# Last layer's cross-attention on eight cores: scores taken from 32 rows of the array, values in 32-column blocks, smaller masks

## The chip, the cores and the metric

The kernel runs on the 8 cores of one Trainium2 chip, the same program on each. A core has a matrix engine (TensorE, PE in the profile, with its weight loads as PEld), a vector engine (VectorE, DVE), a scalar engine (ScalarE, ACT), a general engine (GpSimd, POOL) and queues that issue transfers (SyncE, SP). The metric is the device time of the slowest core in microseconds (us).

## The reference, cut to what matters

Four layers of gated cross-attention and feed-forward run over x (32 sequences of 128 tokens, width 128) with a context of 77 tokens per sequence. The change touches the attention of the last layer alone:

```python
def _split_heads(x):                      # 16 heads of 8 columns
    ...
query = _split_heads(q @ Wq + bq)         # q = layernorm(x), 128 tokens
key_ = _split_heads(k @ Wk + bk)          # k = v = ctx_1024, 77 tokens
value = _split_heads(v @ Wv + bv)
logits = jnp.einsum('bhqd,bhkd->bhqk', query, key_) / jnp.sqrt(...)
weights = jax.nn.softmax(logits, axis=-1)
attn = jnp.einsum('bhqk,bhkd->bhqd', weights, value)
concat = attn.transpose(0, 2, 1, 3).reshape(q.shape[0], -1, EMBED_DIM)
return concat @ Wo + bo
...
x = x + jnp.tanh(g_xattn[3]) * _L3_xattn_ref(_layernorm(x, axis=-1), ctx_1024, ctx_1024, ...)
x = x + jnp.tanh(g_ffn[3]) * _L3_ffn_ref(_layernorm(x, axis=-1), ...)   # 8 experts, top 2
```

## The kernel before, in words

Each core owns 4 sequences. After a first layer that looks at all 32, the layers run one after the other on the core's own four, and the last one is: attention of sequences 0 to 3 (steps `i` of two sequences, `u` = 0 or 1), then the feed-forward layer, which keeps TensorE busy to the end. Nothing schedules this by costs: every engine's queue is written out by hand, and semaphores (`s_ps`, `p`, `s_sub`, `pn`, `pt_ps`, `pt_act`, `oT_ps`, ...) tie them together. The functions are called `cross` on each engine.

The work on one sequence of 128 queries, in the order in which it flows:

- **Scores** (TensorE, `scores`). The query matrix `qT` has the 16 heads of 8 rows on its 128 rows. GpSimd (`keys`, L2801) makes `kM`: the keys once per head, with all rows but the head's own put to zero by `hmask`, 16 x 77 = 1232 columns. So the contraction over 128 rows gives one head's scores in each block of 77 columns. Four heads fill a bank of PSUM (308 columns), and there are four banks, one matrix product each. Products 0 and 1 raise `s_ps` once, products 2 and 3 again.
- **Softmax.** VectorE (`less_max`) takes the maxima of banks 0 and 1 (L2132), of banks 2 and 3 (L2132), forms `nmx` (L2137) and writes banks 2 and 3 less their maxima to SBUF (L2139). ScalarE takes the exponentials of banks 0 and 1 head by head (L864, two groups of four) and those of the other half at once (L871). VectorE sums them (`sums`, L2144) and divides (`over_sum`, L2148 and L2151, into `PN`).
- **Turning.** The 1232 (head, token) pairs are padded to 1280 and turned in 10 chunks of 128 columns (`turn_probs`, L1255), in groups of 4, 4 and 2; ScalarE copies each group to `PT` (`turned_out`, L835).
- **Values** (TensorE, `attend`). GpSimd (`values`, L2806) makes `vblk`, 10 chunks of 128 pairs x 128 columns, in which each pair has its value in its head's 8 columns and zeros elsewhere (`hseg`). Ten products of 128 rows x 128 columns accumulate the output `oT` in one quarter of a bank.
- **Output** (L838 on ScalarE), `project` (TensorE) and the update of `x` (L2156, VectorE).

TensorE's queue of this stage, from `l2f.wait_end(e, "h1")` on, in short:

```text
scores of sequences 0 and 1; tokens and queries of sequences 2 and 3
for s = 0 to 3:  scores of s + 2, if there is one; turn_probs3 of s (3 groups);
                 attend3 of s (3 groups); project3 of s
```

so the scores of sequence s + 2 stand ahead of the turning of sequence s, and behind the projection of s - 1. On ScalarE the exponentials of s + 2 stand between `turned_out` and `outputs` of s; on VectorE `less_max` of s + 2 stands ahead of the sums of s + 1. The four masks of keys and four of values are GpSimd's; those of sequences 2 and 3 wait until the scores (the attend) of sequences 0 and 1 have read the buffer.

In float32 each product is two matmul instructions in the trace, called passes below; a transpose is one.

Of the kernel before, what the change touches and what calls it, by code (L numbers as in the profile page):

```python
# [13 lines left out]
ALU = mybir.AluOpType  # L14
# [50 lines left out]
PAIRS = NH * NT  # L65
NPC = -(-PAIRS // P)
KGROUP = 5
assert KGROUP * NT <= 512
# [84 lines left out]
def build(nc, A, out):  # L153
    with ExitStack() as ctx:
# [9 lines left out]
        ones = sb("ones", [P, P])  # L164
        hmask = sb("hmask", [P, NH])
        hmask2 = sb("hmask2", [P, HG])
# [187 lines left out]
        def carve_l0x(*shapes):  # L354
# [14 lines left out]

        S, PT, kM, qT, vblk, kall, vc, vst, PN = carve(  # L370
            (2, NPC * P), (2, NPC, P), (2, NH, NT), (2, P), (2, NPC, P), (OWN, NT), (NPC, OWN, HD), (NH, OWN, HD), (2, NPC * P), end=FFN_AT)

# [876 lines left out]
        def _(e):  # L1249
# [24 lines left out]
            def cross(s, w, steps):  # L1274
# [8 lines left out]
                def scores(i, u, k):  # L1283
                    s.wait(e, "qT", i, u + 1)
                    s.wait(e, "kM", i, u + 1)
                    for b in (2 * k, 2 * k + 1):
                        if k == 0:
                            s.wait(e, "p", i, 3 * u + b + 1 - 3)
                        else:
                            s.wait(e, "s_sub", i, u)  # L1290
                        m = mm(ps[:, b, 0:4 * NT], qT[:, u, :], kM[:, u, 4 * b:4 * b + 4, :].rearrange("p h t -> p (h t)"))
                    m.then_inc(s["s_ps"], 1)

                def turn_probs(i, u, g):
                    s.wait(e, "pn", i, u + 1)
                    s.wait(e, "pt_act", i, 3 * u + g + 1 - 3)
                    if g == 2:

                        s.wait_end(e, "qT")
                    for j in range(min(4, NPC - 4 * g)):  # L1300
                        m = turn(turned_group(g)[:, j * P:(j + 1) * P], PN[:, u, (4 * g + j) * P:(4 * g + j + 1) * P])
                    m.then_inc(s["pt_ps"], 1)

                def attend(i, u, g):
# [4 lines left out]
                    for j in range(4 * g, min(4 * g + 4, NPC)):  # L1309
                        m = mm(quarter(6, 0), vblk[:, u, j, :], PT[:, u, j, :], j == 0, j == NPC - 1)  # L1310
                    if g == 2:
# [1485 lines left out]
        def _(e):  # L2797
            def cross(s, col, steps):
                def keys(i, u):
                    s.wait(e, "s_ps", i - 1, 2 * (u + 1))  # L2800
                    e.tensor_tensor(kM[:, u], over(kall[:, bt(i, u), :], 1, NH), over(hmask[:, :], 2, NT), ALU.mult)\  # L2801
                        .then_inc(s["kM"], 1)

                def values(i, u):
                    s.wait(e, "oT_ps", i - 1, u + 1)
                    e.tensor_tensor(vblk[:, u].rearrange("p c (h d) -> p c h d", h=NH), over(vc[:, :, bt(i, u), :], 2, NH),  # L2806
                                    over(hseg[:, :, :], 3, HD), ALU.mult).then_inc(s["vb"], 1)

# [274 lines left out]
```

## Time and profile before

| | us |
|---|---|
| median of 3 runs | 607.41 (606.17 to 607.76) |
| the profiled execution, its own time | 608.04 |
| its span on the slowest core (core 7) | 606.2 |
| spans of the 8 cores | 601.8 to 606.2 |
| TensorE busy | 530.5 (88%) |
| VectorE / ScalarE / GpSimd busy | 385.6 / 285.6 / 195.6 |
| the stage of the change on core 7: from the last products of the layer before, which stand right ahead of the scores, to the first expert product of the last layer | 502.10 to 542.35 |

The span runs from a core's first to its last instruction. Busy times are shares of that span and don't say who waits for whom. The granted clock of TensorE is given as a share of 2.4 GHz (0.50 is 1.2 GHz). Times in rows are microseconds from the span's start.

### The profile page before, as it was taken

How to read it: one execution, taken by the hardware profiler on the slowest of the kernel's cores; microseconds unless marked ns; L12 is line 12 of the kernel's file. 1: busy time of each engine (PE TensorE's matmuls, PEld its weight loads, DVE VectorE, ACT ScalarE, POOL GpSimd, SP SyncE). 2: the span in 40 equal slices, each digit the busy share in tenths (PEclk: the TensorE clock that was granted, in tenths of full speed). 3: DMA queues.
4: the chain of work that ended last, by engine and by line, in shares of the span. 5: the costliest groups of instructions: out<-in, count | busy, mean ns of one | idle time of the engine just before them, and what ended most of it. 6: DMA issues, size and time to landing. Idle time of an engine off the chain costs nothing.

```text
span 606.2 us, 13066 instructions; the slowest of 8 cores (601.8 to 606.2 us)
## 1 busy us (share of the span) xinstructions
PE 530.5 (88%) x4737; PEld 416.3 (69%) x4737; DVE 385.6 (64%) x1193; ACT 285.6 (47%) x679; POOL 195.6 (32%) x311
## 2 busy tenths in 40 slices
PE   2699999999995687999799779989889996899898
PEld 1477777777773576985588656656567783789897
DVE  6569898899864873569643427776665746762311
ACT  2257777777772353465522242333251224454443
POOL 7446656656321120101830132743010264220000
PEclk9769999999996797999969998999998998899999
DMA  7852434344220353362000080000000000000000
GB/s 142 221 134 71 119 82 115 100 116 114 69 83 22 110 164 102 89 210 53 1 1 2 2 275 3 1 1 1 1 2 7 5 1 1 2 1 1 0 10 10
DMA packets 41225, 37.03 MB, mean 61 GB/s; under 512 B 7997, under 2 KB 34053, under 8 KB 41066
## 3 DMA queue, kind: packets, MB, share of 16 engines
q1 hardware_dynamic: 40730, 35.89, 21.6%
q8 instruction: 39, 0.64, 0.5%
q10 hardware_dynamic: 432, 0.30, 0.2%
q14 instruction: 24, 0.20, 0.1%
HBM read 25.68 MB, written 0.26 MB: 43 GB/s over the span
## 4 chain that ended last, share of the span: by engine, by line
PE 73%; DVE 11%; ACT 8%; issue 4%; SPq 1%; DMA 1%; POOL 1%; DVEq 0%; ACTq 0%; POOLq 0%
PE ps L1251 68%; PE ps L1255 5%; ACT arena L835 3%; DVE arena L445 1%; DVE arena L2436 1%; ACT arena L864 1%; DMA arena<-arena 1%; SPq L466 1%; DVE arena L2596 1%; DVE smx L2598 1%; SPq L754 1%; ACT arena L1030 1%; DVE arena L2527 0%; DVE arena L2535 0%; DVE arena L2244 0%
## 5 line engine op out<-in xcount | busy, mean ns | idle before, releaser
L1251 PE MATMUL ps<-arena 77*32 77x128 f32 (+12 forms) x3420 | 372.2, 295 | 15.6 <-POOL arena L2958 2.6
L1251 PEld LDWEIGHTS ps<-arena 77*32 77x32 f32 (+8 forms) x3420 | 285.6, 149 | 71.1 <-issue 28.6
L835 ACT ACTIVATE arena<-ps 128x128 f32<-128x128 f32 (+6 forms) x207 | 71.6, 373 | 66.7 <-PE ps L1251 40.2
L913 ACT ACTIVATE arena<-ps 77x512 f32<-77x512 f32 x128 | 75.2, 592 | 35.0 <-PE ps L1251 33.7
L1255 PE MATMUL ps<-eye,arena 128*128 128x128 f32 (+3 forms) x302 | 57.5, 290 | 16.1 <-DVE arena L445 6.4
L1255 PEld LDWEIGHTS ps<-eye,arena 128*128 128x128 f32 (+3 forms) x302 | 35.1, 144 | 38.3 <-issue 27.5
L2207 DVE TENSOR_REDUCE smx<-ps 128x6 f32<-128x462 f32 (+1 forms) x96 | 52.1, 572 | 6.2 <-PE ps L1251 5.4
L1232 ACT ACTIVATE arena<-ps,b 128x256 f32<-128x256 f32 x64 | 26.9, 471 | 25.4 <-PE ps L1251 25.0
L451 POOL TENSOR_TENSOR veps<-mv,eps 128x2 f32<-128x2 f32 (+1 forms) x12 | 2.3, 194 | 110.7 <-DVE mv L439 110.7
L2120 DVE SCALAR_TENSOR_TENSOR x<-ps,comb,x 128x128 f32<-128x128 f32 x32 | 9.7, 346 | 35.6 <-PE ps L1251 35.5
L2596 DVE TENSOR_TENSOR arena<-ps,arena 128x384 f32<-128x384 f32 x24 | 13.4, 558 | 24.7 <-PE ps L1251 24.5
L1251 PE MATMUL ps<-arena,x 77*32 77x128 f32 (+2 forms) x272 | 25.3, 298 | 3.6 <-ACT arena L1030 1.7
L1140 ACT ACTIVATE arena<-arena 128x384 f32<-128x384 f32 x24 | 12.6, 525 | 33.6 <-DVE arena L2600 33.6
L1251 PE MATMUL ps<-arena,w0x 128*128 128x256 f32 (+2 forms) x46 | 19.7, 520 | 8.5 <-DMA b<-b_dram 4.4
L1251 PE MATMUL ps<-w0x,arena 128*77 128x128 f32 (+1 forms) x128 | 25.1, 311 | 2.0 <-ACT arena L835 0.4
L1251 PEld LDWEIGHTS ps<-arena,x 128*128 128x128 f32 (+1 forms) x272 | 21.9, 162 | 6.5 <-issue 3.4
L1251 PE MATMUL ps<-hTall,arena 128*128 128x256 f32 x96 | 24.9, 392 | 0.9 <-ACT hTall L1058 0.9
L1130 ACT ACTIVATE arena<-ps 128x336 f32<-128x336 f32 (+1 forms) x40 | 12.3, 352 | 27.3 <-PE ps L1255 27.0
L1251 PEld LDWEIGHTS ps<-w0x,arena 128*77 128x77 f32 (+1 forms) x128 | 17.4, 176 | 10.0 <-ACT arena L835 7.3
L2931 POOL TENSOR_TENSOR arena<-band,kern 128x768 f32<-128x768 f32 x12 | 18.2, 1514 | 15.6 <-PE ps L1251 14.9
L1172 ACT ACTIVATE arena<-ps 128x512 f32<-128x512 f32 (+1 forms) x16 | 8.7, 542 | 27.4 <-PE ps L1251 27.4
L838 ACT ACTIVATE arena<-ps,b 128x256 f32<-128x256 f32 (+3 forms) x37 | 15.4, 461 | 12.6 <-PE ps L1251 12.6
(283 smaller groups left out, 744.4 us busy)
## 6 DMA issues: line engine op xcount, KB each, us to landing
arena<-arena SPq DMA_DIRECT2D x96, 64.0 KB, 2.5
arena<-arena SPq DMA_DIRECT2D x66, 48.1 KB
arena<-w_dram SPq DMA_DIRECT2D x8, 256.0 KB, 3.7
arena<-w_dram SPq DMA_DIRECT2D x1, 2048.0 KB, 10.8
x<-x_dram SPq DMA_DIRECT2D x3, 512.0 KB, 4.5
arena<-c_shift_dram SPq DMA_DIRECT2D x3, 385.0 KB, 9.9
arena<-bfly_up_dram SPq DMA_DIRECT2D x4, 256.0 KB, 2.8
arena<-wkv_dram SPq DMA_DIRECT2D x4, 256.0 KB, 3.5
```

The lines of the kernel that those rows point to most:

```text
L835: e.activation(out_, in_, ACT.Copy).then_inc(s[name], 1)
L838: e.activation(out_, in_, ACT.Identity, bias=bias).then_inc(s[name], 1)
L913: e.activation(PT0[0:NT, b % 2, 4 * k:4 * k + 4, :].rearrange("p h q -> p (h q)"), ps[0:NT, st_bank(b, k), :], ACT.Exp, scale=HD ** -0.5). ...
L1130: a = e.activation(dst, src, ACT.Copy)
L1140: e.activation(m, m, ACT.Exp, scale=HD ** -0.5).then_inc(l2x["p"], 1)
L1232: a = e.activation(h1_3[:, n % 2, c, :], ps[:, 2 * (n % 2) + b, (c % 2) * 2 * P:(c % 2 + 1) * 2 * P], ACT.Relu, bias=b1_3[:, n, c:c + 1])
L1251: return e.matmul(o_, lhsT, rhs, start=start, stop=stop)
L1255: return e.transpose(o_, in_, eye[0:n, 0:n])
L2120: e.scalar_tensor_tensor(x[:, bt(i, u), :], slot(u), weight(u), x[:, bt(i, u), :], ALU.mult, ALU.add)\
L2207: e.tensor_reduce(smx0[:, b % 2, 2 * p0:2 * p1], ps[:, k, 0:(p1 - p0) * 2 * NT].rearrange("p (h t) -> p h t", t=NT), AX.X, ALU.max)\
L2596: e.tensor_tensor(m, chunk(2 + c % 2), negm[:, block:block + CH, :], ALU.add).then_inc(s["biased"], 1)
L2931: t(e.tensor_tensor(tap3[:, r].rearrange("p (g j) t -> p g j t", g=NG), over(over(band[:, r, :], 1, 3), 1, NG), over(kernels[:, bt(i, u), ...
```

## The change

The arithmetic stays; zeros that were multiplied and added before are left out.

- **Scores.** Bank b holds heads 4b to 4b + 3, whose rows in `qT` are 32b to 32b + 31. Each product now contracts only these 32 rows. The mask needs to tell apart only the four heads within a bank, so `kM` has 4 x 77 = 308 columns in place of 1232, and `hmask` 4 columns. The four products use four different row groups of the array and four banks.
- **Values.** 308 consecutive pairs belong to the four heads whose outputs fill 32 columns. Each chunk of 128 pairs is multiplied only with the 32-column blocks that it has values for: 13 blocks (`VBLOCKS`) in place of 10 full ones. A block's output goes to its 32 partitions, so the blocks stand on four column groups of the array. GpSimd makes these 416 columns with four instructions per sequence in place of one of 1280.
- **Order of the chunks.** `TURN_ORDER` = (0, 3, 5, 8, 1, 4, 6, 9, 2, 7) turns one chunk of each column group first.
- A filler (`KEPT`) keeps the buffers behind at their places. No wait is added or removed.

```diff
+GROUP_PAIRS = PAIRS // 4
+GROUP_CHUNKS = tuple((g * GROUP_PAIRS // P, ((g + 1) * GROUP_PAIRS - 1) // P + 1) for g in range(4))
+VBLOCKS = tuple((g, c) for g, (c0, c1) in enumerate(GROUP_CHUNKS) for c in range(c0, c1))
+TURN_ORDER = (0, 3, 5, 8, 1, 4, 6, 9, 2, 7)
...
-                        m = mm(ps[:, b, 0:4 * NT], qT[:, u, :], kM[:, u, 4 * b:4 * b + 4, :].rearrange("p h t -> p (h t)"))
+                        rows = slice(32 * b, 32 * (b + 1))
+                        m = mm(ps[:, b, 0:4 * NT], qT[rows, u, :], kM[rows, u].rearrange("p h t -> p (h t)"))
...
-                    for j in range(min(4, NPC - 4 * g)):
-                        m = turn(turned_group(g)[:, j * P:(j + 1) * P], PN[:, u, (4 * g + j) * P:(4 * g + j + 1) * P])
+                    for j, c in enumerate(TURN_ORDER[4 * g:4 * g + 4]):
+                        m = turn(turned_group(g)[:, j * P:(j + 1) * P], PN[:, u, c * P:(c + 1) * P])
...
-                        m = mm(quarter(6, 0), vblk[:, u, j, :], PT[:, u, j, :], j == 0, j == NPC - 1)
+                        for k, (t, c) in enumerate(VBLOCKS):
+                            if c == TURN_ORDER[j]:
+                                m = mm(quarter(6, 0)[32 * t:32 * (t + 1)], vblk[:, u, k, :], PT[:, u, j, :],
+                                       g == 0, j >= NPC - 2)
...
-                    e.tensor_tensor(kM[:, u], over(kall[:, bt(i, u), :], 1, NH), over(hmask[:, :], 2, NT), ALU.mult)\
+                    e.tensor_tensor(kM[:, u], over(kall[:, bt(i, u), :], 1, 4), over(hmask[:, :], 2, NT), ALU.mult)\
...
-                    e.tensor_tensor(vblk[:, u].rearrange("p c (h d) -> p c h d", h=NH), over(vc[:, :, bt(i, u), :], 2, NH),
-                                    over(hseg[:, :, :], 3, HD), ALU.mult).then_inc(s["vb"], 1)
+                    k = 0
+                    for g, (c0, c1) in enumerate(GROUP_CHUNKS):
+                        v = e.tensor_tensor(vblk[:, u, k:k + c1 - c0, :].rearrange("p c (h d) -> p c h d", h=4),
+                                            over(vc[:, c0:c1, bt(i, u), :], 2, 4), over(hseg[:, c0:c1, 4 * g:4 * g + 4], 3, HD), ALU.mult)
+                        k += c1 - c0
+                    v.then_inc(s["vb"], 1)
```

TensorE's queue around sequences 0 and 1, before. A row is an operation, output from inputs, the output's partitions x columns, and how many in a row; `eye,arena` are the transposes of the probabilities, `128x308` the scores, `w3x,oT` the projection.

```order
L1251 MATMUL ps<-arena 128x308 x4
L1255 MATMUL ps<-eye,arena 128x128 x10
L1251 MATMUL ps<-arena 128x128 x10
L1251 MATMUL ps<-w3x,oT 128x128
L1251 MATMUL ps<-arena 128x308 x4
```

The same place now (all line numbers of this part of the file are 5 higher):

```order
L1256 MATMUL ps<-arena 128x308 x4
L1260 MATMUL ps<-eye,arena 128x128 x10
L1256 MATMUL ps<-arena 32x128 x13
L1256 MATMUL ps<-w3x,oT 128x128
L1256 MATMUL ps<-arena 128x308 x4
```

Nothing changes its place: 10 products with 128 output partitions became 13 with 32, and the score products look the same here, since the rows show the output and not the 32 rows of contraction.

GpSimd's queue at the end of the program, from the masks of sequences 0 and 1 on, before (`hmask` the keys, `hseg` the values):

```order
L2801 TENSOR_TENSOR arena<-arena,hmask 128x1232
L2806 TENSOR_TENSOR arena<-arena,hseg 128x1280
L2801 TENSOR_TENSOR arena<-arena,hmask 128x1232
L2806 TENSOR_TENSOR arena<-arena,hseg 128x1280
L451 TENSOR_TENSOR veps<-mv,eps 128x2
```

and now:

```order
L2810 TENSOR_TENSOR arena<-arena,hmask 128x308
L2817 TENSOR_TENSOR arena<-arena,hseg 128x96 x2
L2817 TENSOR_TENSOR arena<-arena,hseg 128x128
L2817 TENSOR_TENSOR arena<-arena,hseg 128x96
L2810 TENSOR_TENSOR arena<-arena,hmask 128x308
```

One instruction of values per sequence became four, and every mask is shorter; the order is the same.

## Rows read from the trace of the kernel before

**Rows 1.** The page: span, and the shares of the chain that ended last.

```profile
span 606.2 us, 13066 instructions; the slowest of 8 cores (601.8 to 606.2 us)
PE 73%; DVE 11%; ACT 8%; issue 4%; SPq 1%; DMA 1%; POOL 1%; DVEq 0%; ACTq 0%; POOLq 0%
```

**Rows 2.** The chain in order of time, core 7: start, us, what.

```profile
511.20 0.80 DVE smx L2132
512.00 1.55 DVE nmx L2137
...
521.56 1.36 ACT arena L835 x3
522.92 1.73 ACT arena L864 x8
524.65 0.60 ACT arena L871
```

**Rows 3.** Timeline of TensorE, core 7: start, us, operation, form, count, idle before.

```profile
502.10 2.79 PE L1251 MATMUL ps<-arena 128*128 128x128 f32 x12 [0.74 <-DVE arena L2658]
...
516.48 4.31 PE L1251 MATMUL ps<-arena 128*128 128x308 f32 x8
...
522.30 2.47 PE L1251 MATMUL ps<-arena 128*128 128x128 f32 x20
...
525.57 0.49 PE L1251 MATMUL ps<-w3x,oT 128*128 128x128 f32 x2 [0.79 <-ACT oT L838]
525.89 2.24 PE L1251 MATMUL ps<-arena 128*128 128x308 f32 x8
527.97 1.25 PE L1255 MATMUL ps<-eye,arena 128*128 128x128 f32 x10
...
542.35 2.97 PE L1251 MATMUL ps<-arena 128*128 128x256 f32 x13
```

**Rows 4.** Stretches of core 7: length, PE, PEld, DVE, ACT, POOL busy; clock; DMA.

```profile
516.00:518.00 2.00, 2.00 (x5) 1.50 (x6) 1.42 (x1) 0.81 (x2) 0.00 (x0) 0.50 0.00 0
23.00:39.00 16.00, 14.44 (x105) 10.72 (x105) 12.02 (x28) 6.21 (x14) 8.93 (x17) 0.50 0.81 198
```

**Rows 5.** Timelines of VectorE and GpSimd, core 7, as Rows 3.

```profile
505.64 0.16 DVE L2137 TENSOR_SCALAR nmx<-smx 128x8 f32<-128x8 f32 x1
511.92 1.62 DVE L2137 TENSOR_SCALAR nmx<-smx 128x8 f32<-128x8 f32 x1
528.17 0.80 DVE L2132 TENSOR_REDUCE smx<-ps 128x8 f32<-128x616 f32 x1 [0.24 <-PE ps L1251]
531.54 1.44 DVE L2151 TENSOR_TENSOR arena<-arena,rden 128x1232 f32<-128x1232 f32 x1
533.13 0.35 DVE L2156 SCALAR_TENSOR_TENSOR x<-ps,tg,x 128x128 f32<-128x128 f32 x1 [0.15 <-PE ps L1251]
...
507.15 0.72 POOL L498 TENSOR_TENSOR x<-x,gb 128x256 f32<-128x256 f32 x1 [2.01 <-DVE hn L445]
511.25 2.27 POOL L2801 TENSOR_TENSOR arena<-arena,hmask 128x1232 f32<-128x1232 f32 x1 [1.17 <-PE ps L1251]
```

**Rows 6.** Timeline of TensorE in the third layer: products on parts of the array.

```profile
385.34 0.94 PE L1251 MATMUL ps<-arena 64*128 64x128 f32 x12
389.43 0.64 PE L1251 MATMUL ps<-arena,vaug 128*32 128x128 f32 x16 [0.62 <-ACT arena L1130]
390.00 0.38 PE L1251 MATMUL ps<-hT,w2x 128*128 128x128 f32 x1
...
451.49 1.08 PE L1251 MATMUL ps<-arena,vaug 128*32 128x128 f32 x32
```

**Rows 7.** Core 2: its span, and TensorE's timeline at the stage's start and end.

```profile
core 2: 605.5 us, clock 0.945
...
502.72 2.53 PE L1251 MATMUL ps<-arena 128*128 128x128 f32 x11 [0.74 <-DVE arena L2658]
...
541.66 2.54 PE L1251 MATMUL ps<-arena 128*128 128x256 f32 x11
```

More of the change, by code:

```diff
@@ L164, in build @@
         ones = sb("ones", [P, P])
-        hmask = sb("hmask", [P, NH])
+        hmask = sb("hmask", [P, 4])
         hmask2 = sb("hmask2", [P, HG])
@@ L368, in build @@
         ctxall = wA[:, 4096:4096 + NB * NT].rearrange("p (b t) -> p b t", t=NT)
-        S, PT, kM, qT, vblk, kall, vc, vst, PN = carve(
-            (2, NPC * P), (2, NPC, P), (2, NH, NT), (2, P), (2, NPC, P), (OWN, NT), (NPC, OWN, HD), (NH, OWN, HD), (2, NPC * P), end=FFN_AT)
+        KEPT = (2 * (NH - 4) * NT + 2 * (NPC * P - 32 * len(VBLOCKS)),)
+        S, PT, kM, qT, vblk, _, kall, vc, vst, PN = carve(
+            (2, NPC * P), (2, NPC, P), (2, 4, NT), (2, P), (2, len(VBLOCKS), 32), KEPT, (OWN, NT), (NPC, OWN, HD), (NH, OWN, HD), (2, NPC * P), end=FFN_AT)
         PR, SEL, TIE, RNK, G0, GT, EQ, h1_0, y_0, tri, cur, cnt, need, top, PRT, SELT, thr_b = carve(
@@ L3032 @@
         "before": np.zeros(NB, np.float32), "gates": row("g_xattn", "g_ffn"),
-        "c_eye": np.eye(P, dtype=np.float32), "c_hmask": (heads[:, None] == np.arange(NH)[None, :]).astype(np.float32),
+        "c_eye": np.eye(P, dtype=np.float32), "c_hmask": (heads[:, None] % 4 == np.arange(4)[None, :]).astype(np.float32),
         "c_hmask2": (heads[:, None] % HG == np.arange(HG)[None, :]).astype(np.float32),
```

## The prediction

> **What bounds the kernel now.** I read the page first: 606.2 us of span, and 73% of the chain that ended last is TensorE [rows 1]. That is an average over many stages, so I went to the stage of the change, 502.10 to 542.35 on core 7 [rows 3], and followed the chain there in order of time. It doesn't stay on TensorE: it is TensorE, then a maximum and `nmx` on VectorE, later ScalarE for 1.36 + 1.73 + 0.60 us, and TensorE again [rows 2]. It is a ring through three engines, once round per sequence, in which every part waits for the part before. So a shorter part counts where it is on the ring, and until another engine becomes the ring's floor. Two more things stand in the rows. The clock: TensorE runs at 1.2 GHz (0.50) in 516 to 518 [rows 4]; the scores of sequence 2 took 4.31 us, those of sequence 3, at 2.4 GHz, 2.24 us [rows 3]. And GpSimd: `nmx` of 8 columns took 0.16 us once and 1.62 us the second time, from 511.92 to 513.54, and the key mask on GpSimd ran from 511.25 to 513.52 [rows 5]: VectorE stood until that mask was done. After 542.35 the expert products keep TensorE busy to the end, and nothing of theirs changes, so what the stage gains, the kernel gains.
>
> **The change part by part**, at 2.4 GHz first.
>
> *Scores.* Now 8 passes one after another: 2.24 us, of which about 0.17 is the last one's way out, so 0.26 per pass [rows 3]. Four row groups of 32 don't occur before. The nearest row has two groups of 64, each with a bank of its own: 12 passes of 128 columns in 0.94 us. Full-size passes of 128 columns take 2.47 us for 20 [rows 3], 0.115 each; 12 would be 1.4 + 0.17. Two groups so take half the time, up to a start of 0.1. Bounds for the block of four scores: nothing gained (2.24), two at a time (4 x 0.26 + 0.17 = 1.2), all four at once (2 x 0.26 + 0.17 = 0.7). I take 0.7, since the column groups (next) show four at once.
>
> *Values.* Now 20 passes, 2.47 us [rows 3]. The third layer has the same thing as the change, 128 rows x 32 columns on four column groups: 16 passes in 0.64, 32 in 1.08 us [rows 6], 0.0275 per pass more. 26 passes: 0.64 + 10 x 0.0275 = 0.92 us. Mostly they no longer wait for each other but for ScalarE's copies: the last 8 passes end about 0.45 after the third copy.
>
> *Turning* keeps its 10 transposes, 1.25 us; *project* its 0.49 [rows 3]. The order of the chunks costs nothing.
>
> *Key masks.* 256 columns take 0.72, 1232 take 2.27 us [rows 5], 1.6 ns a column: 308 columns are 0.80. The mask that held `nmx` then ends before VectorE gets there, and the 1.46 us are gone. *Value masks.* On the same line 96 columns are 0.47 and 128 are 0.52, so four instructions are 1.9 us. Nothing waits for them: they start when the attend of s is done and are wanted by that of s + 2, more than 5 us later. If that cover went they would cost 1.9, less than a mask before. The first two sequences' masks lie under the layer before.
>
> The Trainium skill (SBUF — State Buffer, Who interferes with whom) states that a VectorE instruction in the mode that uses both port pairs and a GpSimd instruction exclude each other for a whole instruction. The trace agrees at 513.52 and 513.54; by it a shorter mask could hold `nmx` for 0.8 us at most.
>
> *The ring replayed at 2.4 GHz*, core 7, from these durations. The scores of 0 end 1.5 us earlier but VectorE gets to the second maximum only 0.14 us earlier, as it is busy with the layer before. So the exponentials of 0 start at about 505.6. The scores of 1 wait for these as now and end at 508.1 (511.2 now). `nmx` of 1 ends at 509.8 (513.54). The exponentials and queries follow as now, and the scores of 2 end at 513.2 (520.8). Now VectorE is late: `PN` of 0 ends at 513.7, turning 0 runs to 515, ScalarE does its 1.36 + 1.73 + 0.60 to 518.3, output and projection make 519.2, and the scores of 3 end at 519.75 (528.1). `PN` of 2 ends at 525.3 (532.98) and of 3 at 529.5. From here VectorE is the floor. Its share per sequence is: a first maximum, then from the second maximum at 528.17 to the end of `PN` at 532.98 with no gap over 0.3, 4.8 us, and the update, 0.35 [rows 5]; with 0.8 for the first maximum, 5.95 us. Turning 3 starts at 529.5, its third copy ends at 531.7, the values at 532.2, output and projection bring the first expert product to 533.2. So 542.35 would become 533.2, 9.15 us less.
>
> *The lower clock comes off that.* TensorE will be less busy than now in the stage, so I don't expect the stretches at 0.50 to vanish. The transposes (1.25, or 2.5 at half) and the scores (0.7 or 1.2) are on the ring. Replayed at 0.50 all through, the same queue ends at 539.3, 6.1 us later. I take a third of this, 2.0 us: the stage then lasts 33.1 us, ends at 535.2 on core 7 and gains 7.15. Core 2, the second slowest with 605.5, needs 38.94 us from 502.72 to 541.66 for what takes core 7 40.25 [rows 3, 7], so it gains only 5.8 if it also comes to 33.1. Then core 2 is the slowest: 605.5 - 5.8 = 599.7, against 606.2 before, a gain of 6.5.
>
> *Sum.* The profiled execution had 608.04 of its own time at 606.2 of span; less 6.5 gives 601.5. Its own time is 0.63 above the median of the runs, 607.41, so the median becomes **600.9 us**.
>
> **A rule that speaks against it.** In the row of 16 passes on column groups, these end at 390.07 by the trace, and full-size products begin at 390.00 [rows 6]; I see no stop where the kind of product changes. The Trainium skill (TensorEngine Tiling (Array Packing), Key Properties) states that changing the tiling mode drains TensorE. What that would cost here is the fourth rival.
>
> **The rivals.**
>
> 1. *The scores don't overlap* (chance 0.12). Speaks for it: no row has four row groups, and each product is two passes that follow each other. Against: the row of two groups. Only the values' and the masks' gain stays. The blocks of sequences 2 and 3 are on the ring, with 1.5 us each at 2.4 GHz, 3.1 at 1.2. As the other engines hide part of them, 3.5 to 4.5 of the 6.5 us is lost: 604.9.
> 2. *The clock falls and stays* (slower; 0.05). For it: in 23 to 39 the clock was 0.50 for 16 us although TensorE was busy for 14.44 of them [rows 4]. Place: the whole stage and the first expert products. Price: the stage then ends at 539.3, a gain of 3.1; each us of expert products at 0.50 gives back 0.5. Above 6.2 us the gain is gone, above 10 the kernel is slower than can be told from no change (0.3% is about what a measurement of this kernel can tell). With 16 us it is 3.1 - 8 = -4.9: 612.3. Against: dense full-size products follow, 30 us without a gap.
> 3. *The clock takes back most* (0.06): as 2, with 3 to 8 us of the experts: 606 to 607.5, no change to tell.
> 4. *Drains* (0.10). Seven blocks on parts of the array, entered and left, are 14 changes. With 0.2 us each 2.8 us are lost: 603.7; it would take 0.46 each to make up for the gain, and the seam at 390.00 allows 0.1.
> 5. *The change doesn't do it since the stage isn't the bound*: excluded by the chain, which has no other path through it.
>
> **How the numbers follow.** The forecast has 0.67. Its own range is 598.9 to 602.9: the lower clock between none (2 us better) and two thirds of the stage (2 worse). With rivals 1 and 4 the range is **598.2 to 605.0**. Faster by over 0.3%, under 605.6: 0.67 + 0.10 + 0.10 of rival 1 = 0.87; within 0.3%: the rest of rival 1 and rival 3, 0.08; slower: 0.05.
>
> **What the profile after would show.** Right: a block of scores in 0.7 us at 2.4 GHz and 1.2 to 1.3 at 1.2 GHz; the values' passes ending about 0.45 after ScalarE's third copy; no `nmx` over 0.3; key masks of 0.8; the first expert product 31 to 34 us after 502.10's counterpart (40.25 now); VectorE with hardly a gap between its second maximum and `PN`; spans of cores nearer to each other. Wrong: scores at 1.2 us or more at 2.4 GHz (two at a time, or none), gaps of 0.1 and more ahead of each change of kind, 0.50 after the first expert product, or VectorE and ScalarE instructions that last longer than now.

## The result, and the profile after

The changed kernel takes 601.1 us (median of 20 runs), the kernel before 607.83 us on the same chip (20 runs). The ratio is 0.9896, with a 95% interval of 0.9877 to 0.9916: faster by 1.0%. The ratio leaves out the executions in which the cores of a die ran at a lower clock and longer; the two medians count all 20. Forecast were 600.9 us and a gain of 6.5 us.

The profiled execution had 607.35 us of its own time, more than most of its runs, and its slowest core is core 4. The list of the cores' spans shows what that is:

```profile
core 2: 593.7 us, clock 0.959
...
core 4: 605.5 us, clock 0.929
...
core 7: 593.3 us, clock 0.948
```

Core 4 begins the stage at 508.2 us, the others between 495.7 and 502.5; in the profile before the eight cores began it between 498.8 and 503.3. What core 4 lost, it lost ahead of the change. So I compare the stage itself. From here on "the stage" runs from TensorE's first pass of scores to its first expert product, read in TensorE's timeline of each core (0.55 us less than the forecast's measure before the change, 0.65 after, since the row at its start also holds four other passes). From there to the end it is 63.8 us on every core, before and after.

| stage, us | core 0 | 1 | 2 | 3 | 4 | 5 | 6 | 7 | mean |
|---|---|---|---|---|---|---|---|---|---|
| before | 38.61 | 39.71 | 38.39 | 39.74 | 38.50 | 38.35 | 39.71 | 39.70 | 39.09 |
| after | 33.19 | 32.56 | 32.29 | 32.47 | 33.54 | 32.14 | 33.10 | 32.16 | 32.68 |

That is 5.0 to 7.5 us by core, 6.4 in the mean. The page's chain, whose TensorE share was 73% [rows 1]:

```profile
PE 67%; DVE 14%; ACT 7%; issue 5%; DMA 2%; SPq 2%; POOL 1%; ACTq 1%; DVEq 0%; POOLq 0%
```

TensorE's timeline on core 7, which answers to [rows 3] (start, us, form, count, idle before):

```profile
496.72 1.44 PE L1256 MATMUL ps<-arena 128*128 128x128 f32 x12 [0.74 <-DVE arena L2667]
...
508.16 1.41 PE L1256 MATMUL ps<-arena 32*128 32x308 f32 x8
...
514.80 0.49 PE L1256 MATMUL ps<-w3x,oT 128*128 128x128 f32 x2 [2.00 <-ACT oT L843]
515.22 0.80 PE L1256 MATMUL ps<-arena 32*128 32x308 f32 x8
515.95 1.31 PE L1260 MATMUL ps<-eye,arena 128*128 128x128 f32 x10
517.38 1.25 PE L1256 MATMUL ps<-arena 128*32 128x128 f32 x26
520.63 0.49 PE L1256 MATMUL ps<-w3x,oT 128*128 128x128 f32 x2 [2.00 <-ACT oT L843]
521.62 2.40 PE L1260 MATMUL ps<-eye,arena 128*128 128x128 f32 x10 [0.50 <-DVE arena L2160]
...
529.52 2.75 PE L1256 MATMUL ps<-arena 128*128 128x256 f32 x12
```

The scores of sequence 2 are 1.41 us where they were 4.31, those of sequence 3 0.80 where they were 2.24; the values are 1.25 where they were 2.47. The first expert product comes 32.80 us after the stage's first row (40.25 before). The new thing is in the brackets: TensorE now waits 2.00 us for `oT` and 0.50 us for `PN`.

VectorE on core 7, which answers to [rows 5]:

```profile
504.93 0.16 DVE L2146 TENSOR_SCALAR nmx<-smx 128x8 f32<-128x8 f32 x1
...
515.32 0.35 DVE L2165 SCALAR_TENSOR_TENSOR x<-ps,tg,x 128x128 f32<-128x128 f32 x1
516.05 1.51 DVE L2141 TENSOR_REDUCE smx<-ps 128x8 f32<-128x616 f32 x2 [0.38 <-PE ps L1256]
...
520.12 1.44 DVE L2160 TENSOR_TENSOR arena<-arena,rden 128x1232 f32<-128x1232 f32 x1
521.48 0.35 DVE L2165 SCALAR_TENSOR_TENSOR x<-ps,tg,x 128x128 f32<-128x128 f32 x1
...
524.28 1.44 DVE L2160 TENSOR_TENSOR arena<-arena,rden 128x1232 f32<-128x1232 f32 x1
```

From 509.60 to 525.7 the largest pause of VectorE is the 0.38 us here: on this core it is the floor now. On cores 0, 4 and 6, where the clock was at half for 17.1 us, it still pauses for up to 0.75, 0.98 and 0.72 us. `nmx` takes 0.16 us in all 32 instances of the eight cores (the second took 1.62 us on four cores before and 2.03 us on the other four).

GpSimd and ScalarE on core 7:

```profile
503.66 0.70 POOL L2810 TENSOR_TENSOR arena<-arena,hmask 128x308 f32<-128x308 f32 x1 [0.77 <-PE ps L1256]
512.89 2.53 POOL L2817 TENSOR_TENSOR arena<-arena,hseg 128x96 f32<-128x96 f32 x4 [8.53 <-PE ps L1256]
518.73 1.33 POOL L2817 TENSOR_TENSOR arena<-arena,hseg 128x96 f32<-128x96 f32 x4 [3.31 <-PE ps L1256]
```

```profile
516.64 1.36 ACT L840 ACTIVATE arena<-ps 128x512 f32<-128x512 f32 x3 [1.90 <-PE ps L1260]
```

ScalarE's third copy ends at 518.00, the values at 518.63. The last view is the granted clock on core 7 (length, then PE, PEld, DVE, ACT, POOL busy, clock, DMA), which answers to [rows 4]:

```profile
508.00:510.00 2.00, 2.00 (x13) 1.02 (x12) 1.42 (x2) 0.37 (x1) 0.00 (x0) 0.50 0.00 0
...
500.00:530.00 30.00, 21.29 (x191) 14.76 (x192) 23.44 (x42) 18.14 (x59) 6.84 (x13) 0.77 0.01 2
...
530.00:560.00 30.00, 28.42 (x192) 26.22 (x191) 11.36 (x47) 14.87 (x38) 0.89 (x2) 1.00 0.00 1
```

TensorE was at 1.2 GHz for 13.7 or 17.1 us of the stage, by core; before it was 6.8 or 10.2 us. From the first expert product to the last microseconds of the span it is at 2.4 GHz.

### The profile page after: what moved, and what is told of

It reads as the page before. It is cut to its first block, busy times and chain, and to the rows that moved or that the text cites. A ratio compares the mean times of both kernels' runs of the same rounds, so it can differ in the third digit from the quotient of the medians.

```text
span 605.5 us, 13126 instructions; the slowest of 8 cores (592.1 to 605.5 us)
## 1 busy us (share of the span) xinstructions
PE 525.1 (87%) x4761; PEld 409.8 (68%) x4761; DVE 385.0 (64%) x1193; ACT 286.1 (47%) x679; POOL 186.0 (31%) x323
## 3 DMA queue, kind: packets, MB, share of 16 engines
q1 hardware_dynamic: 40730, 35.89, 22.2%
## 4 chain that ended last, share of the span: by engine, by line
PE 67%; DVE 14%; ACT 7%; issue 5%; DMA 2%; SPq 2%; POOL 1%; ACTq 1%; DVEq 0%; POOLq 0%
PE ps L1256 61%; PE ps L1260 6%; ACT arena L840 3%; DMA arena<-arena 2%; DVE x L2498 1%; DVE arena L2445 1%; SPq L759 1%; ACT arena L869 1%; DVE arena L450 1%; DVE arena L2531 1%; DVE arena L2337 1%; ACTq L471 1%; DVE arena L2605 1%; DVE smx L2607 1%; DMA x<-x_dram 1%
## 5 line engine op out<-in xcount | busy, mean ns | idle before, releaser
L1256 PE MATMUL ps<-arena 77*32 77x128 f32 (+12 forms) x3444 | 358.6, 296 | 19.1 <-ACT arena L869 3.1
L1256 PEld LDWEIGHTS ps<-arena 77*32 77x32 f32 (+9 forms) x3444 | 273.1, 147 | 73.8 <-issue 30.0
L1260 PE MATMUL ps<-eye,arena 128*128 128x128 f32 (+3 forms) x302 | 61.8, 308 | 16.2 <-DVE arena L450 5.8
L1260 PEld LDWEIGHTS ps<-eye,arena 128*128 128x128 f32 (+3 forms) x302 | 38.0, 154 | 40.1 <-issue 28.1
L1256 PE MATMUL ps<-arena,x 77*32 77x128 f32 (+2 forms) x272 | 26.8, 303 | 3.7 <-ACT arena L1035 1.7
L1256 PEld LDWEIGHTS ps<-arena,x 128*128 128x128 f32 (+1 forms) x272 | 23.3, 168 | 6.7 <-issue 3.8
L2239 DVE RECIPROCAL rden<-ps 128x16 f32<-128x16 f32 x32 | 8.2, 255 | 20.1 <-PE ps L1260 19.8
```

The source lines that it names most:

```text
L1256: return e.matmul(o_, lhsT, rhs, start=start, stop=stop)
L1260: return e.transpose(o_, in_, eye[0:n, 0:n])
```

## The experiments

Twelve kernels. The table gives the stage (mean of the eight cores, and from the shortest to the longest), the time in it with the clock at half, and the timed ratio to the kernel before. The experiments ran on three further chips, each with the kernel before timed beside them on the same chip; each stage is read from one profiled execution.

| kernel | stage, us | at half clock, us | ratio, 95% interval |
|---|---|---|---|
| before | 39.09 (38.35 to 39.74) | 6.8 to 10.2 | 1 |
| changed | 32.68 (32.14 to 33.54) | 13.7 to 17.1 | 0.9896 (0.9877 to 0.9916) |
| score half alone | 38.07 (37.96 to 38.15) | 17.1 | 0.9984 (0.9961 to 1.0007) |
| value half alone | 37.88 (36.86 to 38.31) | 6.8 to 10.2 | 0.9987 (0.9958 to 1.0015) |
| changed, wide key masks | 33.97 (33.75 to 34.35) | 13.7 to 17.1 | 0.9938 (0.9912 to 0.9964) |
| changed, one row group | 40.06 (39.05 to 41.14) | 20.5 to 30.7 | 1.0027 (1.0004 to 1.0049) |
| changed, sums on ScalarE | 36.48 (35.89 to 36.99) | 20.5 | 0.9957 (0.9932 to 0.9982) |
| changed, `nmx` first | 32.06 (31.43 to 32.82) | 10.2 to 17.1 | 0.9878 (0.9848 to 0.9907) |
| changed, wide value masks | 34.50 (33.54 to 37.04) | 17.1 to 23.9 | 0.9956 (0.9921 to 0.9990) |
| changed, filled | 30.76 (30.26 to 31.52) | 0 to 6.8 | 0.9879 (0.9844 to 0.9914) |
| score half, masks in pieces | 34.00 (33.88 to 34.13) | 10.2 | 0.9921 (0.9890 to 0.9952) |
| score half, filled | 36.04 (35.05 to 37.51) | 3.4 to 10.2 | 0.9962 (0.9942 to 0.9982) |
| changed, filled, `nmx` first | 31.77 (31.29 to 32.64) | 3.4 to 6.8 | 0.9906 (0.9863 to 0.9948) |
| before, filled | 35.87 (35.84 to 35.89) | 0 | 0.9934 (0.9910 to 0.9958) |

Ratio and stage agree: 6.4 us are 1.05% of 608, and 1.04% were timed.

**The two halves.** The score half has the row groups and the key masks of 308 columns and keeps the values as before (against the changed kernel):

```diff
-                        for k, (t, c) in enumerate(VBLOCKS):
-                            if c == TURN_ORDER[j]:
-                                m = mm(quarter(6, 0)[32 * t:32 * (t + 1)], vblk[:, u, k, :], PT[:, u, j, :],
-                                       g == 0, j >= NPC - 2)
+                        m = mm(quarter(6, 0), vblk[:, u, j, :], PT[:, u, j, :], j == 0, j == NPC - 1)
...
+                    e.tensor_tensor(vblk[:, u].rearrange("p c (h d) -> p c h d", h=NH), over(vc[:, :, bt(i, u), :], 2, NH),
+                                    over(hseg[:, :, :], 3, HD), ALU.mult).then_inc(s["vb"], 1)
```

> Only the score half of the change: each bank's product on its own 32 rows and key masks of 308 columns; the values, their masks of 1280 columns and the turn order are those of the kernel before. Measured from the first score pass to the first expert product, the kernel before takes 38.4 to 39.7 us and the changed one 32.1 to 33.5, by core. Theory (a ring through three engines, in which the shorter score block and the shorter wait of nmx are the larger part and the value block the smaller): 32.5 to 35 us, likeliest 33.6, so about 602 us in all and some 80% of the whole gain. Rival (the value products, with their 20 passes, bound the ring): over 36.5 us, 605 us or more.

The value half is the other part, with the scores as before:

```diff
-                        rows = slice(32 * b, 32 * (b + 1))
-                        m = mm(ps[:, b, 0:4 * NT], qT[rows, u, :], kM[rows, u].rearrange("p h t -> p (h t)"))
+                        m = mm(ps[:, b, 0:4 * NT], qT[:, u, :], kM[:, u, 4 * b:4 * b + 4, :].rearrange("p h t -> p (h t)"))
```

> Only the value half: values in 32-column blocks on four column groups, masks of 416 columns for them, the turn order; scores and key masks of 1232 columns as before. Theory: the ring is still held by the 2.24 us score blocks and by the nmx that waits behind a GpSimd key mask, 37.5 to 39.2 us from the first score pass to the first expert product, so 606 to 608 us. Rival (value products bound the ring): under 36 us, 604 us or less.

The value half does what was expected: 37.88 us. The score half misses: 38.07 us instead of 33.6. Alone the halves give 1.0 and 1.2 us of stage, together 6.4; as timed neither half is clear of no change (both intervals reach past 1). The time shows on VectorE and GpSimd of the score half, core 7:

```profile
516.21 1.44 DVE L2157 TENSOR_TENSOR arena<-arena,rden 128x1232 f32<-128x1232 f32 x1
...
522.88 3.50 DVE L2157 TENSOR_TENSOR arena<-arena,rden 128x1232 f32<-128x1232 f32 x1
```

```profile
516.88 3.02 POOL L2812 TENSOR_TENSOR arena<-arena,hseg 128x1280 f32<-128x1280 f32 x1 [9.99 <-PE ps L1256]
522.70 2.39 POOL L2812 TENSOR_TENSOR arena<-arena,hseg 128x1280 f32<-128x1280 f32 x1 [2.79 <-PE ps L1256]
```

`PN` became ready at 522.88, 0.18 us after the value mask had begun. It lasted 3.50 us instead of 1.44 and ended 1.29 us behind the mask, which was done at 525.09: it had waited for the whole of it. In the sequence before, the first line of each view, the order is the other way round: `PN` began at 516.21, and the mask at 516.88 took 3.02 instead of 2.39 us. In the kernel before the mask always came second, and waited (VectorE, then GpSimd, core 7; the other `PN` is in [rows 5], at 531.54):

```profile
524.21 1.44 DVE L2151 TENSOR_TENSOR arena<-arena,rden 128x1232 f32<-128x1232 f32 x1
```

```profile
524.86 3.04 POOL L2806 TENSOR_TENSOR arena<-arena,hseg 128x1280 f32<-128x1280 f32 x1 [11.34 <-PE ps L1251]
531.90 3.33 POOL L2806 TENSOR_TENSOR arena<-arena,hseg 128x1280 f32<-128x1280 f32 x1 [4.00 <-PE ps L1251]
```

On all eight cores of the score half one `PN` takes 3.49 or 3.50 us. So the score half makes the ring shorter until `PN` and the mask change places, and then VectorE, the floor, pays. TensorE of the score half, core 7, shows what follows from that, and the clock with it:

```profile
526.43 2.39 PE L1260 MATMUL ps<-eye,arena 128*128 128x128 f32 x10 [2.54 <-DVE arena L2157]
528.62 3.85 PE L1256 MATMUL ps<-arena 128*128 128x128 f32 x20
```

```profile
526.00:531.00 5.00, 4.57 (x22) 4.57 (x23) 4.37 (x9) 1.47 (x3) 0.90 (x2) 0.50 0.00 0
```

TensorE waited 2.54 us, and behind that wait the transposes and values ran at 1.2 GHz, 3.85 us instead of 2.47. The Trainium skill (SBUF — State Buffer, Who interferes with whom) calls this sharing of a port pair an exclusive lock; the trace agrees in both directions, with 2.06 us for `PN` and 0.63 us for the mask.

**The mask cut in pieces.** The score half again, with five GpSimd instructions of 256 columns for one of 1280:

```diff
-                    e.tensor_tensor(vblk[:, u].rearrange("p c (h d) -> p c h d", h=NH), over(vc[:, :, bt(i, u), :], 2, NH),
-                                    over(hseg[:, :, :], 3, HD), ALU.mult).then_inc(s["vb"], 1)
+                    for c in range(0, NPC, 2):
+                        v = e.tensor_tensor(vblk[:, u, c:c + 2].rearrange("p c (h d) -> p c h d", h=NH), ...
+                    v.then_inc(s["vb"], 1)
```

> The kernel with only the score half (stage 38.07 us mean over the cores), except that the value masks of 1280 columns are five GpSimd instructions of 256 columns instead of one. The result stays the reference's. Theory (VectorE's product with the reciprocals waited out the mask instruction that was under way: 3.50 us instead of 1.44 in sequence 2's successor): the wait is then at most one piece, some 0.5 us, and with it the stage gets 1.5 us shorter or more, 36.5 us. Rival (the two engines disturb each other over the whole mask, however it is cut): that product still takes over 2.5 us and the stage stays at 38 us.

VectorE, GpSimd and TensorE of it, core 7, at the same place:

```profile
521.23 1.47 DVE L2157 TENSOR_TENSOR arena<-arena,rden 128x1232 f32<-128x1232 f32 x1
```

```profile
520.77 4.16 POOL L2813 TENSOR_TENSOR arena<-arena,hseg 128x256 f32<-128x256 f32 x5 [2.01 <-PE ps L1256]
```

```profile
522.75 1.31 PE L1260 MATMUL ps<-eye,arena 128*128 128x128 f32 x10 [0.68 <-DVE arena L2157]
524.18 2.47 PE L1256 MATMUL ps<-arena 128*128 128x128 f32 x20
```

`PN` takes 1.45 to 1.69 us on the eight cores. The stage is 34.00 us, 4.07 less: twice what the 2.06 us of the lock are, since TensorE's wait is 0.68 instead of 2.54 us and the second fall of the clock is gone as well (10.2 us at half instead of 17.1). The 20 value passes are all there. So the score half is worth 5.1 us, if no mask stops `PN`.

**Wide value masks in the changed kernel.** The products read their 32-column blocks out of it:

```diff
-                                m = mm(quarter(6, 0)[32 * t:32 * (t + 1)], vblk[:, u, k, :], PT[:, u, j, :],
+                                m = mm(quarter(6, 0)[32 * t:32 * (t + 1)], vblk[:, u, c, 32 * t:32 * (t + 1)], PT[:, u, j, :],
```

> The changed kernel, except that the value masks are again one GpSimd instruction of 1280 columns, of which the products read their 32-column blocks. The result stays the reference's. In the run with only the score half, VectorE's product with the reciprocals (1.44 us elsewhere) took 3.50 us where it met such a mask. Theory A (that meeting, not the values' 20 passes, is a good part of what the score half lost): the stage is 1.2 to 2.2 us longer than the changed kernel's 32.68, some 34.5 us, and that product shows over 2.5 us in one sequence. Theory B, the prediction's (value masks are hidden): the stage stays at 32.7 us and the product at 1.44 us in all four.

Theory A holds: 34.50 us, 1.8 more, with the clock at half for 17.1 to 23.9 us instead of 13.7 to 17.1, so that the 1.8 us hold both. VectorE and GpSimd, core 7:

```profile
521.43 2.95 DVE L2160 TENSOR_TENSOR arena<-arena,rden 128x1232 f32<-128x1232 f32 x1
```

```profile
520.69 2.39 POOL L2815 TENSOR_TENSOR arena<-arena,hseg 128x1280 f32<-128x1280 f32 x1 [8.58 <-PE ps L1256]
```

All eight cores have such a `PN` of 2.95 to 3.41 us, four have a second one of 2.29 to 3.11. In the changed kernel the longest is 1.64 us: a mask of 416 columns in four pieces can only hold it for the rest of a piece of 0.35 to 0.40 us. Set beside the score half, which has the same wide masks and the same meeting, this kernel is 3.6 us shorter (34.50 against 38.07), and all that differs is the narrow value products and their order. So the 20 full value passes have a part in the score half's loss too: each of the two edits, masks in pieces or narrow products, recovers most of it, and the two overlap. What the narrow products give where no mask stands in the way wasn't run: the cut masks with full products (34.00) are 1.3 us above the changed kernel, which also has shorter masks.

**Wide key masks in the changed kernel**, 1232 columns again:

```diff
-                        m = mm(ps[:, b, 0:4 * NT], qT[rows, u, :], kM[rows, u].rearrange("p h t -> p (h t)"))
+                        m = mm(ps[:, b, 0:4 * NT], qT[rows, u, :], kM[rows, u, 4 * b:4 * b + 4, :].rearrange("p h t -> p (h t)"))
```

> The changed kernel, except that the key masks are again 1232 columns on GpSimd (2.27 us instead of 0.70); each score product still reads its own 32 rows. The results are the same numbers. Theory (the mask is partly hidden behind VectorE's maxima, and only one nmx in four waits for it): 0 to 2.3 us longer than the changed kernel in the stage, likeliest 0.5, so about 601.5 us. Rival (GpSimd's masks and the VectorE operations that wait for them are the main gain, the overlap of products little): the stage is back above 36 us, the time at 605 or more.

33.97 us, 1.3 more, and the second `nmx` is 1.76 to 1.90 us again on every core. The increase lies in the range of 0 to 2.3 us, above the likeliest 0.5, and the rival of a stage over 36 us is out.

**One row group.** All four score products on rows 0 to 31, so that three quarters of the scores are not the reference's:

```diff
-                        rows = slice(32 * b, 32 * (b + 1))
+                        rows = slice(0, 32)
```

> The changed kernel, except that all four score products of a sequence read rows 0 to 31 of the queries and keys, so that they stand on one row group instead of four; the scores of banks 1 to 3 are then those of the first four heads' channels and not the reference's, while the sizes of everything stay. Theory (the four products run at once only because their row groups differ): each score block is 2.2 us at 2.4 GHz again instead of 0.80, the stage is 34 to 36.6 us, likeliest 35.4, time 603 to 605. Rival (the products are shorter for another reason, or their overlap hides behind VectorE): blocks of 0.8 us, or blocks of 2.2 with a stage under 33.5 us, time 601.

TensorE and the clock on core 7:

```profile
504.03 4.44 PE L1256 MATMUL ps<-arena 32*128 32x308 f32 x8 [2.07 <-ACT arena L869]
...
512.46 4.47 PE L1256 MATMUL ps<-arena 32*128 32x308 f32 x8
...
522.80 2.95 PE L1256 MATMUL ps<-arena 32*128 32x308 f32 x8
```

```profile
500.00:530.00 30.00, 25.01 (x109) 15.35 (x108) 19.39 (x31) 12.93 (x46) 4.74 (x9) 0.57 0.00 1
```

The products are the same but for their rows, so the overlap of row groups is shown: 4.4 us against 1.41 at 1.2 GHz (at 522.80 the clock fell within the block). The price is far above what I expected: 40.06 us, 7.4 more than the changed kernel and 1.0 more than the kernel before. The mean clock in 500 to 530 is 0.57; this kernel had the clock at half for 20.5 or 30.7 us. Why it fell for longer than in the kernel before, whose score blocks are as long, I didn't find out.

**Is VectorE the floor?** Three edits. First, less work for it: ScalarE's exponentials add up the sums of the first eight heads.

```diff
-                                         bias=nmx[:, u, h:h + 1], scale=HD ** -0.5)
+                                         bias=nmx[:, u, h:h + 1], scale=HD ** -0.5, accum_out=den[:, u, h:h + 1])
...
-                    e.tensor_reduce(den[:, u, :], heads(S, u), AX.X, ALU.add).then_inc(s["den"], 1)
+                    e.tensor_reduce(den[:, u, NH // 2:NH], heads(S, u)[:, NH // 2:NH], AX.X, ALU.add).then_inc(s["den"], 1)
```

> The changed kernel, except that ScalarE's eight exponentials of the first half also accumulate their sums, so that VectorE's sum over 1232 columns (1.42 us) covers only the second 616. The result stays the reference's. The changed kernel's stage is 32.1 to 33.5 us by core, mean 32.68. Theory (from the second sequence on VectorE works without a pause and is the floor): about 0.7 us less in each of the four sequences, of which two to three stand on the path, so a stage of 30.5 to 31.5 us and about 599.5 us, if the exponentials keep their 1.84 us for eight. Rival (ScalarE's order or TensorE's clock is the floor): the stage stays within 0.3 us of 32.7, or grows by what the accumulation adds to the exponentials.

It missed: 36.48 us, 3.8 more. ScalarE, core 7:

```profile
517.37 0.33 ACT L869 ACTIVATE arena<-ps,nmx 128x77 f32<-128x77 f32 x1
517.57 0.21 ACT L869 ACTIVATION_READ_ACCUMULATOR arena<-ps,nmx 128x1 f32 x1
517.67 0.34 ACT L869 ACTIVATE arena<-ps,nmx 128x77 f32<-128x77 f32 x1
```

Each sum is read out by an instruction of its own. An exponential comes every 0.30 us (517.37, 517.67) instead of 1.84 / 8 = 0.23, so eight take 0.6 us more, on the way from `nmx` to `oT`, and the clock was at half for 20.5 us. TensorE and VectorE of it, core 7:

```profile
520.87 0.49 PE L1256 MATMUL ps<-w3x,oT 128*128 128x128 f32 x2 [2.29 <-ACT oT L843]
```

```profile
521.39 0.35 DVE L2165 SCALAR_TENSOR_TENSOR x<-ps,tg,x 128x128 f32<-128x128 f32 x1 [1.81 <-PE ps L1256]
```

The projection waits for `oT`, and VectorE for the projection: it now pauses for 1.81 us. ScalarE itself is busy for 18.17 us of 500 to 530, against 18.14 in the changed kernel, so it is not the next floor by its work. What stands close behind VectorE is the way round the ring through the exponentials: 0.6 us more on it, and VectorE waits again. How much of the 3.8 us is this and how much the clock isn't separated.

Second, the same work in another order, `nmx` behind the first maximum:

```diff
                     for k, part in enumerate((first, second)):
+                        if k:
+                            s.wait(e, "pn", i, u + 1 - 2)
+                            s.wait(e, "smax", i, 2 * u + 1)
+                            e.tensor_scalar(nmx[:, u, :], smx[:, u, first], -HD ** -0.5, None, ALU.mult).then_inc(s["nmax"], 1)
...
```

> The changed kernel, except that VectorE computes nmx right behind the first maximum, ahead of the second one, so that ScalarE's first exponentials can start some 0.75 us earlier in each sequence; VectorE's work is the same in sum. Theory (VectorE's occupation is the floor, not the latency through the other engines): the stage shortens by 0 to 0.8 us only, through the queue part ahead of the floor and the 0.38 us that VectorE still waits for scores; 31.9 to 32.7 us. Rival (the latency through the three engines is what counts): four times 0.75 us, a stage under 30.5 us.

32.06 us, 0.6 less: ScalarE's earlier start four times over gives next to nothing, as the theory has it. The 0.6 us may be the clock's: the four cores at 31.4 us had it at half for 10.2 us, the four others, at 32.6 to 32.8, for 13.7 or 17.1.

Third, the clock held up by products that nobody reads:

```diff
+            def fill(n):
+                for _ in range(n):
+                    mm(quarter(5, 3), w3x[:, 0, :], w3x[:, 2, :])
...
+                if s < 2:
+                    fill(7)
                 project3(*of(s))
```

> The changed kernel with products added whose result nobody reads, in places where TensorE otherwise waits: 12 products of 128 columns behind the first sequence's scores, 5 behind the first queries, 7 ahead of the projections of sequences 0 and 1 (two passes of about 0.11 us each at the full clock). The result stays the reference's. Theory (the granted clock falls because TensorE waits much in this stage, and half clock costs the transposes, scores and projections on the path some 2 us): the clock stays at 1.0 for most of the stage and it takes 30 to 31.5 us instead of 32.68. Rival (VectorE's floor hides all that the half clock costs, or the added products delay the needed ones): 32.5 us or more, with the clock at full.

TensorE and the clock, core 3:

```profile
513.51 1.83 PE L1256 MATMUL ps<-w3x 128*128 128x128 f32 x14
515.59 0.49 PE L1256 MATMUL ps<-w3x,oT 128*128 128x128 f32 x2 [0.25 <-ACT oT L843]
...
522.41 1.31 PE L1260 MATMUL ps<-eye,arena 128*128 128x128 f32 x10 [0.49 <-DVE arena L2170]
```

```profile
500.00:530.00 30.00, 25.27 (x258) 18.70 (x255) 25.07 (x45) 17.85 (x58) 6.55 (x15) 1.00 0.01 2
```

The added products lie where TensorE waited 2.00 us. On four cores the clock stays at 2.4 GHz throughout, and these need 30.26 to 30.29 us. On core 5, one of them, VectorE doesn't pause for over 0.3 us from the second sequence's maximum to the end of the last `PN`, 21 us later. The theory holds, and VectorE as the floor at the full clock with it.

**Both edits that helped, together**, `nmx` first and the filling, with fewer products in the places that have become shorter:

```diff
-                    fill(12)
+                    fill(10)
...
-                    fill(5)
+                    fill(4)
```

> The changed kernel with both edits that helped: the added products (10, 4 and 7 in the three kinds of places) that keep the clock up, stage 30.76 us alone, and nmx right behind the first maximum, 32.06 us alone, against 32.68 us. The result stays the reference's. With the clock at full VectorE worked without a pause from the second sequence's maximum on, so theory (VectorE's occupation is the floor) gives 29.5 to 30.5 us, only the queue part ahead of it being shorter, and 598 us or less on a chip where the changed kernel takes 601. Rival (latency counts even at the full clock): under 29 us.

31.77 us, longer than with the filling alone. `nmx`, now earlier, meets the key mask (0.61 to 0.63 us instead of 0.16 in the second sequence; with `nmx` first alone, 0.56 to 0.63 on four cores), and the clock fell on every core for 3.4 or 6.8 us. The number of added products changed with it, so the causes aren't separated. It missed, and no run beats the changed kernel beyond doubt: the ratios of `nmx` first (0.9878) and of the filling (0.9879) have intervals that overlap the changed kernel's.

**How much is the clock?** The filling in the score half (12, 5 and 3 products) and in the kernel before (8, 9 and 3):

```diff
                 for k in range(2):
                     scores3(*of(s), k)
+                if s == 0:
+                    fill(8)
...
                 queries3(1, u)
+                if u == 0:
+                    fill(9)
...
+                if s < 2:
+                    fill(3)
                 project3(*of(s))
```

> The kernel with only the score half, with products added whose result nobody reads where TensorE waits: 12 behind the first sequence's scores, 5 behind the first queries, 3 ahead of the projections of sequences 0 and 1. The result stays the reference's. Theory (the score half lost its gain to the granted clock, which is at half for 17.1 us of its stage, and to a value mask that stops VectorE for 2.06 us): with the clock at full its value blocks are 2.47 us instead of 3.99 and the stage is 34 to 36 us instead of 38.07. Rival (the 20 value passes hold the ring at any clock): 37.5 us or more with the clock at full.

> The kernel before, stage 39.09 us mean over the cores, with products added whose result nobody reads: 8 behind the first sequence's scores, 9 behind the first queries, 3 ahead of the projections of sequences 0 and 1. The result stays the reference's. It tells how much of the change is the clock. Theory (the half clock cost it 2.1 us in one score block of 4.31 us and little else): 36.5 to 37.5 us, so that at the full clock the change is worth about 6 us, as it is without the filling. Rival (what the change gives is mostly the clock's doing, once both are held at full): under 34.5 us.

The score half gets to 36.04 us, at the edge of what was expected: the clock still fell for 3.4 to 10.2 us, and `PN` is still 3.39 to 3.51 us. So both the lock and the clock are in the score half's loss; cutting the mask alone gives 4.07 us (with the clock at half for 10.2 us instead of 17.1), the filling alone 2.03. The kernel before, at full clock on all eight cores, needs 35.87 us, 3.2 less (I had 36.5 to 37.5), and the timed ratio of 0.9934 bears it out. One row for it, core 7:

```profile
500.00:530.00 30.00, 26.40 (x178) 21.91 (x177) 25.51 (x37) 15.60 (x52) 13.59 (x9) 1.00 0.00 1
```

At full clock the change is worth 35.87 - 30.28 = 5.6 us, as it is 6.4. The rival, that it is mostly the clock's doing (a filled stage under 34.5 us), is refuted.

## Why the prediction was right, step by step

1. *The ring of three engines*: held. No single part gives the gain, and each part that was taken back costs 1.3 us or more of the stage: 1.3 the key masks, 1.8 the value masks, 5.2 the score half, 5.4 the value half.
2. *Scores*, forecast 0.7 us at 2.4 GHz and 1.2 at 1.2: they are 0.80 and 1.41. All four run at once.
3. *Values*, forecast 0.45 us behind the third copy: 0.63 (518.00 to 518.63).
4. *Key mask and `nmx`*, forecast 0.80 and 1.46 us gone: 0.70, 0.16 for each `nmx`, and the wide masks cost 1.3.
5. *Value masks*, forecast 1.9 us of GpSimd and nothing for the time: 1.33 us alone, 2.53 where a piece waits for `PN` (core 7, 512.89), and they are hidden. This is the step that fell short. I looked for who waits for a mask's result and found nobody; I didn't ask what else its instruction stops. The narrowing isn't free of effect but worth 1.8 us (with what the clock adds): with the wide masks a faster ring runs its `PN` into them. The replay had assumed without saying so that this doesn't happen, and with four short pieces it doesn't (at most 0.20 us), so the sum came out right without having looked. Costed in the same way, the score half alone was expected at 33.6 us and took 38.07.
6. *The replay at 2.4 GHz* gave 31.1 us, 30.55 in this section's measure; four filled cores at full clock need 30.28. That replay had no price for a change of kind, which exists (see *Drains* below), so part of this agreement is terms that offset each other.
7. *The lower clock*, 2.0 us: 32.68 - 30.28 = 2.4. The third that was taken of 6.1 us was a choice, not a sum, so that it fits is in part luck. The stretches at half clock grew from 6.8 or 10.2 to 13.7 or 17.1 us. They cost less than the 3.2 us of the kernel before; I put that down to what lies in them, as the block of 4.31 us alone had lost 2.07 us there and one of 1.41 loses 0.61, but no run separates it.
8. *Core 2 is the slowest*, since both it and core 7 would come to 33.1 us, and so the kernel gains 6.5 and not core 7's 7.15: it isn't, though these two did gain 6.1 and 7.5. The stages differ by 1.4 us among the cores as before, and the spans didn't come nearer to each other either (592.1 to 605.5 in this profile, 601.8 to 606.2 before). Which core begins the stage last changes from one execution to the next, by more than the cores' stages differ. That the median, 601.1 us, is so near to 600.9 owes something to luck: the mean gain of the eight stages, 6.4, happens to be near the 6.5 that this step gave.
9. *VectorE is the floor*: held at full clock, and the way round the ring stands close behind. A sequence was forecast at 5.95 us; on core 7 the updates of `x` at 515.32 and 521.48 are 6.16 apart.

The rivals. *The scores don't overlap* was priced at 604.9 us, a loss of 3.5 to 4.5 us. Made to happen, it loses 7.4 us and the kernel is no faster than before. I had counted two blocks and let the other engines hide part of them; the run shows every block longer, two of them 4.4 us, and the clock at half for 20.5 or 30.7 us of the stage. Had this rival come true, the range would have missed it.

*Drains* came true in part, at about half its price. From the projection's first pass to the scores' first it is 0.42 us now (514.80 to 515.22) and was 0.32 before (525.57 to 525.89, [rows 3]), with the same two passes of the projection between. By the single passes' starts, at 2.4 GHz and without a wait, the step at this seam is 0.205 us instead of 0.112, and from the last block of values to the next full-size product 0.202 instead of 0.112 on all eight cores. From the scores to the transposes it is 0.35 us, hardly more than the 0.34 from the first to the second pass of each score product, so nothing shows there. At the first two kinds of seam a change costs some 0.09 us; by the forecast's 14 changes that would be 1.3 us of TensorE at most. How much of it lies on the ring wasn't measured. The forecast had read no stop from the seam at 390.00, where the rows overlap by 0.07 us; two full-size rows overlap by 0.16 or 0.17 (527.97 against 528.13 in [rows 3]), so the same 0.1 us was there. The Trainium skill (TensorEngine Tiling (Array Packing), Key Properties) states that changing the tiling mode drains TensorE; the trace agrees, with these 0.09 us.

*The clock stays low*: it didn't; the clock is 1.00 in 530 to 560 on core 7, and no core falls to half between its first expert product and the last microseconds of its span.

## What to carry to other kernels

An instruction of GpSimd that nobody waits for can still stand in VectorE's way, and whether it does depends on which of the two comes first; so ask after every speedup whether they have changed places, and cut such an instruction in pieces where they might. Two halves of a change that each give 0.1 to 0.2%, not clear of no change, can give 1.0% together: one half alone may leave the other's cost on the ring, or bring two instructions together that did not meet before, so don't drop a half because its own run shows little. And a price that is worked out at one clock holds only as long as the edit doesn't move the clock. Compare the starts of passes across a seam and not whether the rows overlap: full-size rows overlap by 0.16 us here, so a seam that overlaps by 0.07 hides 0.1 us.

## What was not expected of the hardware

The changed kernel, with less work for TensorE, had the clock at half for longer, and added products shortened that time, by enough to matter: 46 added passes of no use shortened the stage of the kernel before by 3.2 us, its time by 0.66% (0.42 to 0.90). It isn't a rule of busy time alone: the value half, with less work too, kept its 6.8 to 10.2 us, and with one row group TensorE was busy for 25.01 us of 500 to 530 (21.29 in the changed kernel) at a mean clock of 0.57 (0.77). A sum that ScalarE accumulates in an exponential cost an `ACTIVATION_READ_ACCUMULATOR` of 0.21 us behind each, so that they came every 0.30 us instead of 0.23. And a full `PN` of 1232 columns waits for a whole mask instruction under way, 2.39 us, not only small ones as `nmx` did.
